# Attention over 64-token blocks: the moves of the probabilities, the lag of the weighted sum, the order of the V copies and products on zeros

## The chip, the cores and the metric

The kernel runs on the 8 cores of one Trainium2 chip; each core takes an eighth of the batch (64 of 512 blocks, 4,096 tokens), with no traffic between cores. The metric is the device time of the slowest core in microseconds (us). Each core has TensorE (PE), VectorE (DVE), ScalarE (ACT), GpSimd (POOL) and SyncE (SP), and 16 DMA engines that serve the queues of SyncE, ScalarE and GpSimd.

## The reference

```python
Q = jnp.einsum('bnd,hdk->bhnk', x, W_Q)      # x: 512 x 64 x 128, 8 heads of 32
K = jnp.einsum('bnd,hdk->bhnk', x, W_K)
V = jnp.einsum('bnd,hdk->bhnk', x, W_V)
scores = jnp.einsum('bhnk,bhmk->bhnm', Q, K) * SCALE
attn = jax.nn.softmax(scores, axis=-1)
ctx = jnp.einsum('bhnm,bhmk->bhnk', attn, V)
ctx = ctx.transpose(0, 2, 1, 3).reshape(x.shape[0], x.shape[1], H * ATT)
res = x @ W_res
return jax.nn.relu(ctx + res)
```

## The kernel before

A core's 4,096 tokens are 32 tiles of 128 (two blocks each) and 16 pairs of tiles. All work goes pair by pair in a pipeline written out by hand: each engine has a function `step(s)`, and `s` runs from 0 to `STEPS - 1`. Every engine works through its instructions in the written order and waits on semaphores.

What happens to pair q:

- x is rounded to fp32r by ScalarE (`round_x`, L514, four steps ahead), and the rest `x_lo` is formed by GpSimd (`rest_x`, L271). Each projection is three products (`three_products`, L296), so keys, queries, V and residual of a pair are six products of 256 columns each.
- Keys and queries are projected by TensorE two steps ahead (in step q - 2) and copied from PSUM by ScalarE (`copy_keys`, `copy_queries`). There is one PSUM bank for keys and one for queries, so `project_keys(q)` waits until the queries of pair q - 1 have been copied (L317).
- In step q TensorE forms the scores in two halves (`first_scores`, `second_scores`, L342), with the keys of pair q + 2 between them. The scores have two banks in all: the first half waits until VectorE has shifted those of the pair before.
- VectorE takes row maxima (L630), subtracts them (L642) and, for pairs 1 to 14 (`DMA_PAIRS`), transposes in 32 x 32 blocks (`turn_blocks`, L660).
- In step q + 1 ScalarE takes the exponential (`exp`, L541).
- The 32 x 32 blocks are then in the wrong partitions. `move_blocks` (L202) puts them right with 16 DMAs from SBUF to SBUF, each of 32 rows. They are issued for a group of two pairs at once, every other step: 10 by SyncE and 6 by GpSimd. Pairs 0 and 15 are transposed by TensorE instead (`transpose`, L401).
- The weighted sum (`attend`, L413, 64 small products) follows in step q + 5 (`LAG`), as TensorE's first work of the step; the last two pairs are exchanged, so that pair 15 comes in step 19 and pair 14 in step 20. Pair 0 comes at the end of step 3.
- V of a pair is projected at the end of the step two before its weighted sum (`project_v`, L363) and copied by ScalarE with four instructions (`copy_v`, L518, L530). There is one V bank: `project_v(q)` waits until V of pair q - 1 has been copied. The residual (`project_res`, L381) is projected one step before the sum.
- VectorE inverts and applies the sums of the probabilities (L666, L671) and adds the residual (L697); ScalarE takes the relu (`finish`, L557); SyncE stores four tiles at a time (`store`, L215), behind its moves.

ScalarE's order in a middle step is: exponential of pair s - 1, relu, rounding of x, four copies of V, keys, queries. GpSimd's is: `x_lo`, then the moves if there are any. Before the first products TensorE multiplies zeros seven times (`WARM_UPS`).

## Time and profile before

| | us |
|---|---|
| median of 3 runs | 124.19 |
| lowest and highest run | 122.91, 130.01 |
| the profiled execution | 123.52 |
| span of its slowest core (core 4) | 121.8 |
| spans of its cores | 117.5 to 121.8 |
| busy on core 4: TensorE | 103.8 (85%) |
| VectorE | 85.2 (70%) |
| ScalarE | 72.6 (60%) |
| GpSimd | 39.0 (32%) |

The profile is of one execution. The span runs from the first to the last instruction of a core, and the execution's own time is 1.7 us longer than the longest span. Mean granted clocks of TensorE lie between 0.917 (core 3) and 0.991 (core 0) of full speed. Busy shares are averages over a start, a middle of equal steps and an end, so the chain of waits and the timelines of single steps say more about what sets the time than the shares do.

### The profile page before, as it was taken

To read this page: it belongs to the slowest core of one execution; us is meant where nothing else is said; L and a number is where in the kernel's file an instruction comes from. 1 tells how busy PE (TensorE), PEld (TensorE's weight loads), DVE (VectorE), ACT (ScalarE), POOL (GpSimd) and SP (SyncE) were. 2 spreads that over 40 slices of the span, in tenths; PEclk is the share of its full clock that TensorE was granted. 3 is DMA by queue.
4 is the path that set the end of the run, shared out by engine and by line. 5 is a ranking of instruction groups with operands and counts; after the bars stand their busy time and mean duration, and the time that the engine had idled before them with its cause. 6 is when DMAs were issued, how large, how long until landed. Compare 5 with 4: busy or idle time off the path is not lost.

```text
span 121.8 us, 5495 instructions; the slowest of 8 cores (117.5 to 121.8 us)
## 1 busy us (share of the span) xinstructions
PE 103.8 (85%) x2455; PEld 90.2 (74%) x2455; DVE 85.2 (70%) x108; ACT 72.6 (60%) x147; POOL 39.0 (32%) x78
## 2 busy tenths in 40 slices
PE   5949696699969999798979899998987699999930
PEld 2538586599859888697969797888886598898820
DVE  0655657869796978796969695969696953944850
ACT  4143337567688393949394939384898155199440
POOL 7238102742094083207420562045003535000000
PEclk9999999985999999999999999999999555799995
DMA  3795000140145036362734273516361738215174
GB/s 104 209 338 211 0 5 5 44 108 25 46 131 178 0 91 176 92 178 66 224 87 153 51 217 85 174 49 197 81 205 27 218 98 268 55 49 172 48 198 103
DMA packets 10663, 14.51 MB, mean 119 GB/s; under 512 B 2320, under 2 KB 7440, under 8 KB 10512
## 3 DMA queue, kind: packets, MB, share of 16 engines
q1 hardware_dynamic: 8960, 11.28, 30.7%
q0 software_dynamic: 1536, 2.76, 8.4%
q8 instruction: 19, 0.31, 1.1%
q10 hardware_dynamic: 144, 0.13, 0.3%
q14 instruction: 4, 0.03, 0.1%
HBM read 2.62 MB, written 4.19 MB: 56 GB/s over the span
## 4 chain that ended last, share of the span: by engine, by line
PE 49%; DVE 18%; issue 12%; ACT 12%; DMA 5%; SPq 1%; POOL 1%; POOLq 0%
PE score_banks L342 14%; PE ctx_banks L431 10%; PE v_bank L305 8%; DVE shifted L642 7%; PE res_bank L305 7%; PE key_bank L305 7%; ACT v_blocks L530 6%; DMA x_in<-x_t 5%; DVE row_max L630 4%; DVE turned L660 4%; ACT out_sb L557 2%; PE query_bank L305 2%; ACT out_sb L563 1%; ACT x_hi L516 1%; DVE out_sb L697 1%
## 5 line engine op out<-in xcount | busy, mean ns | idle before, releaser
L630 DVE TENSOR_REDUCE row_max<-score_banks 128x16 f32<-128x1024 f32 x16 | 19.6, 1225 | 19.6 <-PE score_banks L342 19.6
L209 POOL DMA_DIRECT2D probs_t<-probs x48 | 23.8, 503 | 17.8 <-ACT probs L541 17.8
L541 ACT ACTIVATE probs<-turned 128x1024 f32<-128x1024 f32 x14 | 14.8, 1059 | 23.1 <-DVE turned L660 23.1
L342 PE MATMUL score_banks<-kT,qT 32*64 32x64 f32 x1024 | 23.3, 229 | 4.5 <-DVE shifted L642 3.1
L530 ACT ACTIVATE v_blocks<-v_bank 64x256 f32<-64x256 f32 x60 | 22.9, 381 | 5.4 <-PE v_bank L305 4.8
L342 PEld LDWEIGHTS score_banks<-kT,qT 32*64 32x64 f32 x1024 | 18.8, 137 | 8.9 <-issue 3.2
L275 POOL TENSOR_TENSOR x_lo<-x_in,x_hi 128x256 fp32r<-128x256 f32 x15 | 11.0, 733 | 44.3 <-ACT x_hi L516 44.3
L431 PE MATMUL ctx_banks<-v_blocks,probs_t 128*32 128x66 f32 x960 | 19.1, 237 | 0.0
L431 PEld LDWEIGHTS ctx_banks<-v_blocks,probs_t 128*32 128x32 f32 x960 | 16.5, 120 | 2.0 <-issue 0.4
L660 DVE STREAM_TRANSPOSE turned<-shifted 128x1024 f32<-128x1024 f32 x14 | 17.4, 1246 | 0.5
L642 DVE TENSOR_TENSOR shifted<-score_banks,row_max 128x1024 f32<-128x1024 f32 x14 | 17.1, 1218 | 0.2
L305 PE MATMUL v_bank<-w_lo,x_hi 128*128 128x256 f32 x31 | 10.3, 332 | 3.2 <-ACT v_blocks L530 3.2
L671 DVE TENSOR_TENSOR context_sb<-ctx_banks,inv_sum 128x512 f32<-128x512 f32 x15 | 10.4, 692 | 0.5
L305 PE MATMUL res_bank<-w_lo,x_hi 128*128 128x256 f32 x27 | 8.9, 330 | 1.9 <-DVE out_sb L697 1.9
L305 PE MATMUL key_bank<-x_hi,w_lo 128*128 128x256 f32 x30 | 10.3, 344 | 0.1
L305 PEld LDWEIGHTS v_bank<-w_lo,x_hi 128*128 128x128 f32 x31 | 6.1, 196 | 5.1 <-ACT v_blocks L530 4.8
L305 PE MATMUL query_bank<-x_hi,w_lo 128*128 128x256 f32 x30 | 9.8, 328 | 0.0
L512 ACT ACTIVATE qT<-query_bank 128x512 f32<-128x512 f32 x15 | 8.9, 595 | 1.3 <-PE query_bank L305 1.1
L557 ACT ACTIVATE out_sb<-out_sb 128x512 f32<-128x512 f32 x14 | 8.7, 620 | 1.4 <-DVE out_sb L697 1.3
L697 DVE TENSOR_TENSOR out_sb<-res_bank,context_sb 128x512 f32<-128x512 f32 x13 | 8.9, 684 | 0.4
L507 ACT ACTIVATE kT<-key_bank 128x512 f32<-128x512 f32 x14 | 8.3, 596 | 1.4 <-PE key_bank L305 1.1
L305 PE MATMUL v_bank<-w_hi,x_hi 128*128 128x256 f32 x31 | 9.0, 290 | 0.0
(80 smaller groups left out, 182.8 us busy)
## 6 DMA issues: line engine op xcount, KB each, us to landing
probs_t<-probs SPq DMA_DIRECT2D x60, 64.0 KB
out<-out_sb SPq DMA_DIRECT2D x7, 512.0 KB, 3.8
probs_t<-probs POOLq DMA_DIRECT2D x36, 64.0 KB
x_in<-x_t SPq DMA_DIRECT2D x1, 1024.0 KB, 9.4
x_in<-x_t SPq DMA_DIRECT2D x1, 640.0 KB, 7.3
probs_t<-probs SPq DMA_DIRECT2D x20, 32.0 KB
probs_t<-probs POOLq DMA_DIRECT2D x12, 32.0 KB
w_in<-w_t SPq DMA_DIRECT2D x2, 128.0 KB, 2.8
```

The lines of the kernel that those rows point to most:

```text
L209: eng.dma_start(probs_t[g % 4][to:to + BLOCK, n, u, :, :].rearrange("p u hp k -> p (u hp k)"), probs[g % 2][BLOCK * n:BLOCK * n + BLOCK, c ...
L275: nc.gpsimd.tensor_tensor(x_lo[:, c], x_in[:, c], x_hi[:, c].bitcast(fp32), ALU.subtract).then_inc(x_split, 1)
L305: last = nc.tensor.matmul(psum, stationary, moving, start=(n == 0), stop=(n == 2))
L342: last = nc.tensor.matmul(score[j][N * b:N * b + N, u, 2 * c + i, :], qT[q % 2][rows, c, tok], kT[q % 2][rows, c, tok], start=True, stop=True)
L431: last = nc.tensor.matmul(ctx_of(q, u)[BLOCK * n:BLOCK * n + BLOCK].rearrange("p (j hp) e -> p j hp e", j=2)[:, :, hp, :], probs_t[t // GT ...
L530: last = nc.scalar.activation(v_blocks[q % 3][64 * j:64 * j + 64, :, b, :, j, 0:ATT], v[:, :, j, :, :], ACT.Copy)
L541: nc.scalar.activation(probs[2 * q // GT % 2][:, :, u, :].rearrange("p c u k -> p c (u k)"), turned[q % 2][:, :, :], ACT.Exp, scale=SCALE) ...
L557: nc.scalar.activation(o, o, ACT.Relu).then_inc(finished, 1)
L630: nc.vector.tensor_reduce(out=row_max[q % 2][:, :], in_=score_banks[:, :].rearrange("p (h k) -> p h k", k=N), axis=AX.X, op=ALU.max).then_ ...
L642: last = nc.vector.tensor_tensor(shifted[q % 2][:, :].rearrange("p (kh h k) -> p h kh k", kh=2, h=2 * H), score_banks[:, :].rearrange("p ( ...
L660: nc.vector.transpose(turned[q % 2][:, :, :].rearrange("p c q -> p (c q)"), shifted[q % 2][:, :]).then_inc(turns_made, 1)
L671: nc.vector.tensor_tensor(context_sb[q % 2][:, :, :].rearrange("p u (h k) -> p u h k", h=H), ctx_psum[:, :, :, 0:ATT], inv_sum[q % 2][:, : ...
```

## The change

- `LAG` goes from 5 to 3: the weighted sum of pair q comes in step q + 3, the run has 19 steps instead of 21, and V and the residual of a pair are projected and copied two steps earlier.
- Probabilities are moved pair by pair, in every step from 2 to 15, with 16 DMAs of half the size. SyncE issues 7 of them, ScalarE 4 (behind a wait for its own exponential, and ahead of its copies of keys and queries) and GpSimd 5. In all they are 98, 56 and 70 issues, where there were 80, none and 48. `wait_moved` counts semaphores of each of the three queues, four sets instead of two, and stands ahead of every weighted sum and every exponential from pair 5 on.
- ScalarE copies V first in its step, ahead of the exponential; V of pair 0 is copied a step earlier, behind the exponential of step 2.
- TensorE multiplies zeros (512 columns) 8 times at the start, then 2 times ahead of the first queries, 4 times ahead of the keys of pair 1, 2 times ahead of step 0, and 4 times at the end of each of steps 0, 1 and 2.
- The end is written out anew: V of pairs 13 and 14 is projected inside steps 14 and 15, residuals of pairs 12 and 13 at their ends, and the weighted sums of pairs 13, 15 and 14 remain for steps 16 to 18.

```diff
@@ -50,15 +50,14 @@
     LAST_TILES = [TILES - 2, TILES - 1, TILES - 4, TILES - 3]
-    LAG = 5
+    LAG = 3
     CTX_STEP = [3] + [q + LAG for q in range(PE_FIRST, PAIRS)]
     CTX_STEP[-2:] = CTX_STEP[:-3:-1]
     CTX_PAIR = {s: q for q, s in enumerate(CTX_STEP)}
     STEPS = PAIRS + LAG
     RAMP = LAG + 1
-    SP_BLOCKS, POOL_BLOCKS = range(10), range(10, QB * QB)
+    SP_BLOCKS, ACT_BLOCKS, POOL_BLOCKS = range(7), range(7, 11), range(11, QB * QB)
     X_LOADS = [(0, PAIR), (PAIR, 3 * PAIR), (3 * PAIR, 8 * PAIR), (8 * PAIR, TOKENS)]
-    WARM_UPS = 7
     ctx = ExitStack()
     with ctx:
@@ -129,8 +128,9 @@
         turns_made = sem("turns_made")
         transposed = sem("transposed")
         exped = sem("exped")
-        moved = [sem(f"moved{i}") for i in range(2)]
-        pool_moved = [sem(f"pool_moved{i}") for i in range(2)]
+        moved = [sem(f"moved{i}") for i in range(4)]
+        act_moved = [sem(f"act_moved{i}") for i in range(4)]
+        pool_moved = [sem(f"pool_moved{i}") for i in range(4)]
         v_projected = sem("v_projected")
         v_copied = sem("v_copied")
         res_projected = sem("res_projected")
@@ -169,7 +169,7 @@
         def on_scores(q):
-            return q == LAST_PAIRS[0] - 2
+            return LAG > 3 and q == LAST_PAIRS[0] - 2
         def last_res(t):
@@ -189,26 +189,23 @@
             return sum(i not in DMA_TILES for i in range(t + 1))
-        def wait_moved(eng, t):
-
-            uses = len(range(t // GT, DMA_TILES.start // GT - 1, -2))
-            eng.wait_ge(moved[t // GT % 2], uses * 16 * len(SP_BLOCKS))
-            eng.wait_ge(pool_moved[t // GT % 2], uses * 16 * len(POOL_BLOCKS))
-
-        def first_of_group(q):
-
-            return 2 * q % GT == 0 or q == DMA_PAIRS.start
-
-        def move_blocks(eng, g, blocks, done):
-
-            u = slice(max(DMA_TILES.start - g * GT, 0), min(DMA_TILES.stop - g * GT, GT))
+        def wait_moved(eng, q):
+
+            uses = 16 * len(range(q, 0, -4))
+            eng.wait_ge(moved[q % 4], uses * len(SP_BLOCKS))
+            eng.wait_ge(act_moved[q % 4], uses * len(ACT_BLOCKS))
+            eng.wait_ge(pool_moved[q % 4], uses * len(POOL_BLOCKS))
+
+        def move_blocks(eng, q, blocks, done):
+
+            u = slice(2 * q % GT, 2 * q % GT + 2)
             for i in blocks:
                 n, c = i // QB, i % QB
                 kh, j = c // 2, c % 2
                 to = BLOCK * (2 * j + kh)
-                eng.dma_start(probs_t[g % 4][to:to + BLOCK, n, u, :, :].rearrange("p u hp k -> p (u hp k)"),
-                              probs[g % 2][BLOCK * n:BLOCK * n + BLOCK, c, u, :].rearrange(
-                                  "p u k -> p (u k)")).then_inc(done[g % 2], 16)
+                eng.dma_start(probs_t[q // 2 % 4][to:to + BLOCK, n, u, :, :].rearrange("p u hp k -> p (u hp k)"),
+                              probs[q // 2 % 2][BLOCK * n:BLOCK * n + BLOCK, c, u, :].rearrange(
+                                  "p u k -> p (u k)")).then_inc(done[q % 4], 16)
         @block.sync
         def _(sp):
@@ -220,10 +217,10 @@
                 sp.dma_start(rows, out_sb[i][:, u:u + tiles, :]).then_inc(stored[i], 16)
             def step(s):
-                if s - 1 in DMA_PAIRS and (s % 2 == 0 or s == DMA_PAIRS.stop):
+                if s - 1 in DMA_PAIRS:
                     sp.wait_ge(exped, s)
-                    move_blocks(sp, (s - 1) // 2, SP_BLOCKS, moved)
+                    move_blocks(sp, s - 1, SP_BLOCKS, moved)
                 done = CTX_PAIR.get(s, LAST)
                 if done % 2 == 1 and done < LAST_PAIRS[0]:
                     store(2 * done - 2, GT, finished, done + 1)
@@ -278,10 +275,10 @@
             def step(s):
                 if s + 4 < PAIRS:
                     rest_x(s + 4)
-                if s - 1 in DMA_PAIRS and (s % 2 == 0 or s == DMA_PAIRS.stop):
+                if s - 1 in DMA_PAIRS:
                     pool.wait_ge(exped, s)
-                    move_blocks(pool, (s - 1) // 2, POOL_BLOCKS, pool_moved)
+                    move_blocks(pool, s - 1, POOL_BLOCKS, pool_moved)
             set_zeros()
             rest_x(1)
@@ -329,6 +326,11 @@
                     last = three_products(query_psum(q)[:, c, :], slice(F + c * 128, F + c * 128 + 128), columns(q),
                                           False)
                 last.then_inc(queries_projected, 1)
+
+            def keep_busy(n, bank):
+
+                for _ in range(n):
+                    nc.tensor.matmul(bank, zeros[:, 0:128], zeros[:, :], start=True, stop=True)
             def score_rows(q, i):
@@ -424,8 +426,8 @@
                         pe.wait_ge(exped, PAIRS)
                     pe.wait_ge(v_copied, q + 1)
-                if q in DMA_PAIRS and t % 2 == 0 and first_of_group(q):
-                    wait_moved(pe, t)
+                if q in DMA_PAIRS and u == 0:
+                    wait_moved(pe, q)
                 for hp in range(HP):
                     for n in range(QB):
                         last = nc.tensor.matmul(
@@ -450,7 +452,7 @@
                         if s + 2 < PAIRS:
                             project_keys(s + 2)
                         else:
-                            project_v(CTX_PAIR[s + 2])
+                            project_v(s - 1)
                     second_scores(s)
                 if s - 1 in range(PE_FIRST):
                     transpose(2 * s - 2)
@@ -463,37 +465,40 @@
                     if s == 0:
                         project_keys(s + 2)
                     project_queries(s + 2)
+                if s == 0:
+                    keep_busy(4, ctx_banks[:, 0:512])
                 if s < RAMP:
                     context(s)
-                if s == LAST + 2:
+                if s in (1, 2):
+
+                    pe.wait_ge(exped, 1)
+                    keep_busy(4, ctx_banks[:, 0:512])
+                if s == LAST + 1:
                     transpose(TILES - 2)
                     transpose(TILES - 1)
-                if s == LAST + 1:
-
-                    project_res(CTX_PAIR[s])
                 if CTX_PAIR.get(s + 2, 0) not in (0,) + LAST_PAIRS and s not in (LAST - 1, LAST):
                     project_v(CTX_PAIR[s + 2])
-                if s == LAST + 2:
-
-                    for q in LAST_PAIRS:
-                        project_v(q)
-
-                if s < LAST and CTX_PAIR.get(s + 1, 0) > 0:
+                if s == LAST + 1:
+
+                    project_v(LAST)
+                if s <= LAST and CTX_PAIR.get(s + 1, 0) > 0:
                     project_res(CTX_PAIR[s + 1])
-                if s > LAST + 1 and CTX_PAIR[s] not in LAST_PAIRS:
-                    project_res(CTX_PAIR[s])
                 if s == STEPS - 1:
                     for t in LAST_TILES:
                         project_last_res(t)
+            spare = ctx_banks[:, 0:512]
             pe.wait_ge(zeros_set, 1)
-            for _ in range(WARM_UPS):
-                nc.tensor.matmul(v_bank[:, :], zeros[:, 0:128], zeros[:, :], start=True, stop=True)
-            for q in range(2):
-                project_keys(q)
-                project_queries(q)
+            keep_busy(8, spare)
+            project_keys(0)
+            keep_busy(2, spare)
+            project_queries(0)
+            keep_busy(4, spare)
+            project_keys(1)
+            project_queries(1)
+            keep_busy(2, spare)
             for s in range(STEPS):
                 step(s)
@@ -534,9 +539,9 @@
             def exp(q):
                 act.wait_ge(turns_made, q - DMA_PAIRS.start + 1)
-                if 2 * q % GT == 0 and q - 3 in DMA_PAIRS:
-
-                    wait_moved(act, 2 * q - 2 * GT)
+                if q - 4 in DMA_PAIRS:
+
+                    wait_moved(act, q - 4)
                 u = slice(2 * q % GT, 2 * q % GT + 2)
                 nc.scalar.activation(probs[2 * q // GT % 2][:, :, u, :].rearrange("p c u k -> p c (u k)"),
                                      turned[q % 2][:, :, :], ACT.Exp, scale=SCALE).then_inc(exped, 1)
@@ -564,26 +569,28 @@
             def step(s):
-                early_v = s == RAMP - 1 or s >= LAST - 1
-                if early_v and CTX_PAIR.get(s + 1, LAST) not in LAST_PAIRS:
+                if s >= CTX_STEP[0] and CTX_PAIR.get(s + 1, LAST) not in LAST_PAIRS:
                     copy_v(CTX_PAIR[s + 1])
-                if s == LAST + 3:
-                    for q in LAST_PAIRS:
-                        copy_v(q)
+                if s == LAST + 1:
+                    copy_v(LAST - 1)
+                if s == LAST + 2:
+                    copy_v(LAST)
                 if s - 1 in range(PE_FIRST):
                     exp_turned_by_pe(s - 1)
                 if s - 1 in DMA_PAIRS:
                     exp(s - 1)
-                if s == CTX_STEP[0]:
+                if s == CTX_STEP[0] - 1:
                     copy_v(0)
-                if s == LAST + 2:
+                if s == LAST + 1:
                     exp_turned_by_pe(LAST)
                 if CTX_PAIR.get(s - 1, LAST) not in LAST_PAIRS:
                     finish(CTX_PAIR[s - 1])
                 if s + 4 < PAIRS:
                     round_x(s + 4)
-                if not early_v and CTX_PAIR.get(s + 1, 0) > 0:
-                    copy_v(CTX_PAIR[s + 1])
+                if s - 1 in DMA_PAIRS:
+
+                    act.wait_ge(exped, s)
+                    move_blocks(act, s - 1, ACT_BLOCKS, act_moved)
                 if s + 2 < PAIRS:
                     copy_keys(s + 2)
                     copy_queries(s + 2)
@@ -719,8 +726,7 @@
                 contexts = CTX_PAIR.get(s, LAST) < LAST
                 if contexts and s >= RAMP:
-                    if s != LAST + 1:
-                        context(s)
+                    context(s)
                     if s >= LAST:
                         add_residual(CTX_PAIR[s])
                 if s < PAIRS:
@@ -729,9 +735,6 @@
                     add_residual(CTX_PAIR[s])
                 if s < PAIRS:
                     shift(s)
-                    if s == LAST:
-
-                        context(s + 1)
                     if s in DMA_PAIRS:
                         turn_blocks(s)
                 if contexts and s < RAMP:
```

## Rows read from the trace of the kernel before

**Rows 1.** The page: the granted clock in 40 slices of the span.

```profile
PEclk9999999985999999999999999999999555799995
```

**Rows 2.** The chain of waits, whole span: start us, length us, what.

```profile
20.91 0.67 PE score_banks L342 x32
...
46.32 1.26 DVE turned L660
...
51.00 0.98 PE v_bank L305 x6
51.98 0.72 PE res_bank L305 x6
52.70 1.07 PE ctx_banks L431 x64
53.76 0.62 PE score_banks L342 x32
54.39 0.90 PE key_bank L305 x6
55.29 0.67 PE score_banks L342 x32
...
58.97 1.26 DVE turned L660
...
97.23 1.92 PE ctx_banks L431 x64
```

**Rows 3.** ScalarE's timeline, one step: start, length, operation, count, idle before.

```profile
53.74 1.06 ACT L541 ACTIVATE probs<-turned 128x1024 f32<-128x1024 f32 x1 [1.69 <-DVE turned L660]
54.71 0.62 ACT L557 ACTIVATE out_sb<-out_sb 128x512 f32<-128x512 f32 x1
55.23 0.40 ACT L516 ACTIVATE x_hi<-x_in 128x256 fp32r<-128x256 f32 x1
55.53 1.55 ACT L530 ACTIVATE v_blocks<-v_bank 64x256 f32<-64x256 f32 x4
57.11 0.60 ACT L507 ACTIVATE kT<-key_bank 128x512 f32<-128x512 f32 x1
57.61 0.59 ACT L512 ACTIVATE qT<-query_bank 128x512 f32<-128x512 f32 x1
```

**Rows 4.** Timeline of ScalarE and its queue in the first 3 us.

```profile
0.81 0.40 ACTq L592 DMA_DIRECT2D x_in<-x_t  x1
1.24 1.28 ACT L516 ACT_TABLE_LOAD   x1 [1.24 <-PEq L775]
```

**Rows 5.** The moves' line: issue time ns min/median/max on SyncE's queue.

```profile
L209 SPq DMA_DIRECT2D probs_t<-probs x80: 507/592/1772, 21.6 to 107.5; - x80
```

**Rows 6.** SyncE's timeline, one group of moves and the store behind it.

```profile
54.83 7.70 SPq L209 DMA_DIRECT2D probs_t<-probs  x10
62.57 0.58 SPq L220 DMA_DIRECT2D out<-out_sb  x1
```

**Rows 7.** TensorE's timeline at the start: the seven products on zeros.

```profile
1.27 3.17 PE L493 MATMUL v_bank<-zeros 128*128 128x512 bf16 x7 [1.27 <-DVE zeros L741]
```

**Rows 8.** VectorE's timeline: maxima of pair 3, of one middle pair with its shift, of pair 15.

```profile
26.52 1.23 DVE L630 TENSOR_REDUCE row_max<-score_banks 128x16 f32<-128x1024 f32 x1 [1.16 <-PE score_banks L342]
...
55.98 1.23 DVE L630 TENSOR_REDUCE row_max<-score_banks 128x16 f32<-128x1024 f32 x1 [1.17 <-PE score_banks L342]
57.12 0.68 DVE L697 TENSOR_TENSOR out_sb<-res_bank,context_sb 128x512 f32<-128x512 f32 x1
57.72 1.22 DVE L642 TENSOR_TENSOR shifted<-score_banks,row_max 128x1024 f32<-128x1024 f32 x1
...
102.92 1.22 DVE L630 TENSOR_REDUCE row_max<-score_banks 128x16 f32<-128x1024 f32 x1 [1.89 <-PE score_banks L342]
```

**Rows 9.** The page's DMA issues: count, KB each, us to landing.

```profile
out<-out_sb SPq DMA_DIRECT2D x7, 512.0 KB, 3.8
```

**Rows 10.** TensorE's timeline near the end: the last weighted sum.

```profile
113.95 1.14 PE L431 MATMUL ctx_banks<-v_blocks,probs_t 128*32 128x66 f32 x64
```

## The prediction

> **What bounds the kernel now.** I read the clock slices of the page first: apart from slices 10 and 32 to 35 TensorE has its full clock [rows 1]. Then the chain of waits over the middle of the run, where the transposes of two steps apart start at 46.32 and 58.97, so a step takes 6.33 [rows 2]. TensorE's own work in a step is weighted sum 1.07, first scores 0.62, keys 0.90, second scores 0.67, queries 0.90 (six products, as the keys), V and residual 0.72 each (six of one shape): 5.60. Some 0.7 us is left, and the chain shows where it goes: TensorE waits ahead of V's products (51.00) for ScalarE's copy of the previous V, which stands in ScalarE's order behind the exponential, which waits for VectorE's transpose [rows 2]. On ScalarE's own timeline the exponential comes after 1.69 us of idling, then relu, rounding of x, four copies of V, keys and queries, without a pause [rows 3]. So the loop is: scores, maxima, shift, transpose, exponential, V copies, V products.
>
> **The steady step after the change.** V is copied ahead of the exponential, into those 1.69 us, so that wait goes. What is late next? TensorE alone would need 5.60. VectorE's loop (maximum 1.14, residual 0.60, shift 1.25, then 0.14 to first scores 0.62, keys 0.90, second scores 0.67 and 0.02) is 5.34 [rows 2]. But ScalarE gets four DMA issues a step, behind a wait for its own exponential and ahead of the copies of keys and queries. Two rows price one. While the only issue of ScalarE's queue runs (0.40), nothing starts there: its table load begins at 1.24, 0.03 after the issue's end [rows 4], so an issue holds ScalarE's in-order stream. A move of probabilities takes SyncE's queue 592 ns at the median, 507 at least [rows 5], and in series, gaps and long ones included, 7.70/10 = 0.77 [rows 6]. The number of rows moved (32) stays, only their length halves, so I leave the price. Four cost between 4 x 0.63 = 2.5 (median and a gap of 0.04) and 3.1 us; I take 0.68 each, 2.72, nearer the median, since the queue pauses between its fours.
>
> ScalarE's cycle is then: V copies 1.58, exponential 1.06 and 0.03, four issues 2.72 (relu and rounding run beside them) and 0.03, keys 0.50, queries 0.55 [rows 3]: 6.47 (6.25 to 6.85). That is above TensorE's 5.60 and VectorE's 5.34. TensorE has to wait for it, because keys two steps on (`project_keys`) need the copied queries of one step on. So **the steady step is no shorter than before; its bound moves from a chain through V to ScalarE's issue time.** Before, SyncE and GpSimd alone moved, and neither bound anything.
>
> **The other queues.** SyncE: 14 moves and a store in two steps, 14 x 0.74 + 0.58 = 10.9 of 12.9 us; it fits. Its store waits for the relu of the next step, with the next seven moves behind it: they start some 1.1 us later every other step. GpSimd: 0.73 for x_lo and 5 x 0.5 per step, 3.2 of 6.5, five instead of three on average; it waits for the rounding, which stands ahead of ScalarE's issues. `wait_moved` now guards a sum three steps on. From the start of a ScalarE step the exponential ends at 2.67; on store steps the moves are issued from 3.8 to 8.7 us and land by 11.7 if a landing takes 3 us, below the 3.8 of a store eight times as large [rows 9]. TensorE is free for that sum at 10.5, and need not begin it before 11.3, since its keys wait for ScalarE anyway: it is up to 0.4 late in every other step, and maxima and V's products lie some 2 us ahead of ScalarE's need. Cost on the path: 0; if ScalarE's cycle were short, this would be the next bound (rival A).
>
> **The ramp.** (a) Two 512-column products stand right ahead of the first scores: seven took 3.17 us at half clock, 0.43 each, so 0.21 at full clock [rows 7], +0.43. The eighth ahead of the keys, the two ahead of the queries and the four behind them lie in TensorE's wait for x; the fours in steps 0 to 2 in its wait for VectorE: nothing. (b) Step 2. V of pair 0 is ready 0.72 after the second scores (21.58 + 0.72 + 0.43 = 22.7) and is copied right there; then four issues from 22.8 to 25.5, keys and queries until 26.6; keys of step 3 follow at 26.65 and reach VectorE's maximum 0.91 + 0.69 later, at 28.25, against 26.52 [rows 2, 8]. So +1.73 with (a). From there on the ScalarE cycle rules, where steps 3 to 5 were shorter than 6.33 before.
>
> **The end.** Maximum 13 comes at 28.25 + 10 x 6.47 = 92.95. In step 14 V of pair 13 needs the copy of V 12: one cycle, plus 1.58 and 0.72 in place of keys 0.91: +7.85, 100.8. Step 15: exponential, issues, V copies: 1.09 + 2.72 + 1.58 = 5.4, **106.2, against 102.92** [rows 8]. The drain has three weighted sums instead of five, and the last one starts later than maximum 15 by: 4.27 (maximum, residual, shift, transpose) + 1.09 + 2.72 + V copies 1.58 + two exponentials 1.1 (of 512 columns each, as the copies of keys and queries) + relu 0.52 + V copies 1.58 + 0.05 + the sum before it 0.92, all from maximum 14, less 5.4: 8.45, against 113.95 - 102.92 = 11.03 [rows 8, 10]. Last sum at 114.65; from it to the end 121.8 - 113.95 = 7.85 as before: 122.5.
>
> (c) Clock. Half clock fell here between 94.8 and 105, where the sums took 1.92 instead of 1.07 [rows 1, 2]. Steps 14 to 18 now hold longer waits for ScalarE. If all of the two last sums and last twelve products fell under it, that costs 0.85 x 2 + 0.7 and some 1 us in steps 14 and 15, 3.4; at best nothing, and the ramp's own drop (slice 10) may go, a gain of about 1. I take +1.0 between -1 and 3.4. Span 123.5. The profiled execution ran 123.52 with a span of 121.8, 1.7 outside it: **125.2 us**, 1.4% above that execution and 0.8% above the median of 124.19. Nearer than 2% a measurement here does not tell from no change.
>
> **Rivals.**
> A, ScalarE's issues cost little, or lie beside its copies: then TensorE bounds. With issues at nothing its cycle is 4.4 (relu and rounding then count); at 0.40, the one issue seen on that queue, 5.5. Period 5.65, or 5.9 through the late moves: the maxima, shift and transpose 4.27, exponential 1.06, wait for the store 1.1, moves 4.9, landing 3, and 3.3 from the sum to the next maximum are 17.6 for three steps. Start 27.5, ten steps of 5.8, then 6.2 + 5, tail 7.5, end 7.85, clock and outside 2.7: **115 (113 to 117)**. For it: ScalarE was idle 1.69 a step. Against: rows 4 and 5. The rule that gives it: the Trainium skill, "DMA: Bandwidth & Descriptors", section "Issuing engines are not separate DMA queues", says that issuing on several engines saves only the sequencer's issue time, usually small next to the transfer. Here the trace disagrees on "small": ten moves need 7.70 us of issuing, and the DMA engines stand far below full load.
> B, slower: ScalarE's stream does not run ahead of its arithmetic, so the issues begin when rounding starts, 1.49 us after the exponential's start instead of 1.09 (at 55.23, against 53.74 + 1.09) [rows 3], and the long issues (0.77) come too: 6.47 + 0.4 + 0.36 = 7.2. Eleven times 0.75 plus 1.5 in step 2: **about 135; from a cycle of 6.6 on, with the clock's 1 us, it is slower than 2%.** For it: one issue of ten on SyncE is long. Against: relu starts before the exponential ends, so at least one instruction is dispatched ahead.
> C, the moves bind at three steps: needs a landing above 5 us; then each store step costs 1 us, six of them, 131. Counted with B. That the change does nothing is excluded: the order changes in every step.
>
> **Chances.** Forecast (cycle 6.25 to 6.85, own range 121.5 to 130.5) 0.48; A 0.33; B and C 0.19. Within the forecast two thirds lie within 2% (121.7 to 126.7), a third above. Faster by over 2%: 0.33. Within: 0.32. Slower: 0.35. The range takes in the forecast and most of A, and leaves out B's upper part: 113.5 to 130.5.
>
> **What would show it.** Right: ScalarE without idle in the middle, four issues of about 0.6 between exponential and keys copy, TensorE waiting ahead of keys for the queries' copy, steps of 6.3 to 6.8 from step 3 on, maximum 15 near 106. Wrong: steps of 5.6 to 5.9 with ScalarE idling (A), issues starting only at the rounding (B), weighted sums waiting for DMA (C). The forecast fails most easily on the price of a ScalarE issue: each 0.1 us of it is 0.4 a step and 5 us in all.

## The result, and the profile after the change

The changed kernel takes **132.99 us** (median of 4 runs, 131.38 to 133.21) against 124.82 for the kernel before, measured beside it: ratio **1.072 (95% interval 1.050 to 1.094)**, slower by 7%. The ratio compares the fast executions of each kernel alone, so it is not the quotient of the two medians. The forecast was 125.2 with a range up to 130.5; the time lies above the range. The profiled execution ran 133.07 with a span of 131.3 on core 0, 1.8 outside it.

The page of the changed kernel: granted clock, the chain that ended last (by engine, then its first lines), and the moves in its list of DMA issues (count, KB each, us to landing).

```profile
PEclk9999999999689999999999999999999955558689
...
PE 32%; ACT 30%; ACTq 16%; DVE 9%; issue 8%; DMA 3%; DVEq 0%
...
probs_t<-probs SPq DMA_DIRECT2D x98, 32.0 KB, 2.3
probs_t<-probs POOLq DMA_DIRECT2D x70, 32.0 KB, 2.0
probs_t<-probs ACTq DMA_DIRECT2D x56, 32.0 KB, 2.2
```

ScalarE and its DMA queue (ACTq) now hold 46% of the chain. The moves land in 2.0 to 2.3 us, so the late-landing rival C is out. The clock falls to half at the end, as in [rows 1], and in two slices between a quarter and a third of the way, somewhat later than before.

ScalarE's timeline in one middle step, core 0 (columns as in [rows 3]):

```profile
57.72 1.06 ACT L546 ACTIVATE probs<-turned 128x1024 f32<-128x1024 f32 x1
58.69 0.62 ACT L562 ACTIVATE out_sb<-out_sb 128x512 f32<-128x512 f32 x1
58.81 0.51 ACTq L206 DMA_DIRECT2D probs_t<-probs  x1
59.21 0.40 ACT L521 ACTIVATE x_hi<-x_in 128x256 fp32r<-128x256 f32 x1
59.36 2.18 ACTq L206 DMA_DIRECT2D probs_t<-probs  x3
61.64 0.60 ACT L512 ACTIVATE kT<-key_bank 128x512 f32<-128x512 f32 x1 [2.03 <-issue]
62.14 0.59 ACT L517 ACTIVATE qT<-query_bank 128x512 f32<-128x512 f32 x1
62.61 1.56 ACT L535 ACTIVATE v_blocks<-v_bank 64x256 f32<-64x256 f32 x4
64.20 1.06 ACT L546 ACTIVATE probs<-turned 128x1024 f32<-128x1024 f32 x1
```

The 1.69 us of idling ahead of the exponential [rows 3] are gone. In their place the copy of the keys waits 2.03 us, and all of that lies under the four issues: it starts 0.10 after the last of them ends. From one exponential to the next it is 6.48. This is the cycle of ScalarE that was forecast.

What was not: VectorE's maxima (L637), of pairs 3 and 4, then of pairs 13 and 14, core 0. In brackets stands VectorE's idle time before each.

```profile
28.21 1.22 DVE L637 TENSOR_REDUCE row_max<-score_banks 128x16 f32<-128x1024 f32 x1 [2.56 <-PE score_banks L344]
39.45 1.23 DVE L637 TENSOR_REDUCE row_max<-score_banks 128x16 f32<-128x1024 f32 x1 [1.16 <-PE score_banks L344]
...
97.60 1.23 DVE L637 TENSOR_REDUCE row_max<-score_banks 128x16 f32<-128x1024 f32 x1 [1.04 <-PE score_banks L344]
...
105.29 1.23 DVE L637 TENSOR_REDUCE row_max<-score_banks 128x16 f32<-128x1024 f32 x1 [2.59 <-PE score_banks L344]
```

Maximum 3 is where it was forecast (28.25). Then one single step takes 11.24 us. From maximum 4 to 13 nine steps take 58.15, 6.46 each. The chain of waits over the long step, core 0 (start, length, what):

```profile
28.21 1.24 DVE row_max L637
...
29.47 1.24 DVE shifted L649
...
30.73 1.25 DVE turned L667
31.97 0.15 DVE inv_sum L673
...
32.15 0.70 DVE context_sb L678
...
32.95 0.70 DVE out_sb L704
...
33.69 1.65 PE res_bank L302 x6
35.35 1.89 PE ctx_banks L433 x64
37.23 0.62 PE score_banks L344 x32
37.85 0.91 PE key_bank L302 x6
...
```

Not one piece of it is ScalarE's. The residual product of pair 1 needs the bank that VectorE reads when it adds the residual of pair 0 (L704), and that addition stands behind maximum, shift, transpose and scaling. The sum of pair 1, the scores, the keys and the second scores stand behind the residual on TensorE. Residual and sum run at half clock: 1.65 and 1.89 for the 0.72 and 1.07 of [rows 2]. At the end of the kernel the same wait comes back, with the columns of the chain again:

```profile
106.43 0.69 DVE out_sb L704
...
107.17 1.65 PE res_bank L302 x6
108.82 1.92 PE ctx_banks L433 x64
...
113.38 1.06 PE score_banks L344 x32
```

Maximum 14 is at 105.29 and maximum 15, behind the last of these rows, at 114.51: 9.22 us where 5.4 were forecast. This wait is not new. The kernel before has it in the same step, here VectorE's maximum 14 and TensorE's first residual product, core 4:

```profile
93.70 1.22 DVE L630 TENSOR_REDUCE row_max<-score_banks 128x16 f32<-128x1024 f32 x1 [1.04 <-PE score_banks L342]
...
95.58 0.58 PE L305 MATMUL res_bank<-w_lo,x_hi 128*128 128x256 f32 x1 [1.94 <-DVE out_sb L697]
```

Its maximum 15 is at 102.92 [rows 8], 9.22 later, the same length. All eight of its cores wait 1.94 or 1.95 there, and the step takes 6.14 to 9.22, the short ones at full clock. The change did not bring this loss; it left it in place.

### The profile page after: what moved, and what is told of

Read it like the earlier page. It is cut to its first block, busy times and chain, and to the rows that moved or that the text cites. A ratio compares the mean times of both kernels' runs of the same rounds, so it can differ in the third digit from the quotient of the medians.

```text
span 131.3 us, 5650 instructions; the slowest of 8 cores (124.4 to 131.3 us)
## 1 busy us (share of the span) xinstructions
PE 111.5 (85%) x2473; PEld 94.5 (72%) x2476; DVE 84.3 (64%) x108; ACT 71.7 (55%) x147; POOL 49.9 (38%) x100
## 4 chain that ended last, share of the span: by engine, by line
PE 32%; ACT 30%; ACTq 16%; DVE 9%; issue 8%; DMA 3%; DVEq 0%
ACTq L206 15%; ACT v_blocks L535 12%; ACT probs L546 7%; PE score_banks L344 7%; PE ctx_banks L433 6%; PE res_bank L302 4%; PE v_bank L302 4%; ACT qT L517 4%; ACT out_sb L562 4%; PE key_bank L302 4%; DMA w_in<-w_t 3%; PE ctx_banks L333 2%; DVE row_max L637 2%; DVE turned L667 2%; DVE shifted L649 2%
## 5 line engine op out<-in xcount | busy, mean ns | idle before, releaser
L206 POOL DMA_DIRECT2D probs_t<-probs x70 | 34.6, 501 | 14.1 <-ACT probs L546 14.1
L637 DVE TENSOR_REDUCE row_max<-score_banks 128x16 f32<-128x1024 f32 x16 | 19.6, 1225 | 24.3 <-PE score_banks L344 24.3
L433 PE MATMUL ctx_banks<-v_blocks,probs_t 128*32 128x66 f32 x960 | 20.5, 247 | 0.8 <-issue 0.8
L433 PEld LDWEIGHTS ctx_banks<-v_blocks,probs_t 128*32 128x32 f32 x960 | 17.9, 126 | 3.0 <-issue 1.8
L302 PE MATMUL res_bank<-w_lo,x_hi 128*128 128x256 f32 x29 | 10.5, 362 | 6.8 <-DVE out_sb L704 6.8
L302 PEld LDWEIGHTS res_bank<-w_lo,x_hi 128*128 128x128 f32 x29 | 6.2, 213 | 9.2 <-DVE out_sb L704 9.0
L302 PE MATMUL v_bank<-w_lo,x_hi 128*128 128x256 f32 x31 | 9.6, 309 | 1.5 <-ACT v_blocks L535 1.5
L704 DVE TENSOR_TENSOR out_sb<-res_bank,context_sb 128x512 f32<-128x512 f32 x14 | 9.6, 684 | 0.3
L333 PE MATMUL ctx_banks<-zeros 128*128 128x512 bf16 x25 | 8.3, 461 | 1.7 <-DVE zeros L744 1.3
L521 ACT ACTIVATE x_hi<-x_in 128x256 fp32r<-128x256 f32 x16 | 6.4, 406 | 5.5 <-DMA x_in<-x_t 5.5
```

The lines of the kernel that those rows point to most:

```text
L206: eng.dma_start(probs_t[q // 2 % 4][to:to + BLOCK, n, u, :, :].rearrange("p u hp k -> p (u hp k)"), probs[q // 2 % 2][BLOCK * n:BLOCK * n ...
L302: last = nc.tensor.matmul(psum, stationary, moving, start=(n == 0), stop=(n == 2))
L333: nc.tensor.matmul(bank, zeros[:, 0:128], zeros[:, :], start=True, stop=True)
L433: last = nc.tensor.matmul(ctx_of(q, u)[BLOCK * n:BLOCK * n + BLOCK].rearrange("p (j hp) e -> p j hp e", j=2)[:, :, hp, :], probs_t[t // GT ...
L637: nc.vector.tensor_reduce(out=row_max[q % 2][:, :], in_=score_banks[:, :].rearrange("p (h k) -> p h k", k=N), axis=AX.X, op=ALU.max).then_ ...
```

## The experiments

Theory after the result: three things are added to the old loop, the issues of ScalarE, the wait for the residual's bank (the products `project_res` behind VectorE's `add_residual`), and the sum that at a lag of three follows the one before it within a step. Rivals: the zeros' effect on the clock; the moves pair by pair as such. Each group of four ran on one chip beside its own runs of the kernel before: 123.65 for e1 to e4 and 123.83 for e5 to e8 (one chip), 124.23 for e9 to e12 (another); for these last there is no ratio with an interval. The changed kernel's own runs stood beside 124.82, so a difference to its 132.99 compares runs taken at different times.

**e1: the changed kernel without ScalarE's moves.** SyncE issues 7, GpSimd 9.

```diff
-    SP_BLOCKS, ACT_BLOCKS, POOL_BLOCKS = range(7), range(7, 11), range(11, QB * QB)
+    SP_BLOCKS, POOL_BLOCKS = range(7), range(7, QB * QB)
```

> The changed kernel with ScalarE's four moves of each step given to GpSimd (SyncE 7, GpSimd 9). Theory 1 (two loops stand side by side in the middle: ScalarE's cycle of about 6.47 us with its four issues, and a loop of 6.14 through the residual: VectorE adds the residual, only then TensorE may form the next one, then weighted sum, scores, keys, scores, maxima): the middle step falls to 6.14, not lower; M4 to M13 shrinks from 58.2 to 55.3 us on the slowest core, the tail by 2.5, in all 127 +- 1.5. Theory 2 (ScalarE's issues alone make up the loss): the step falls to TensorE's own 5.6, in all 119 to 121.

129.66 us (127.95 to 130.29), ratio 1.049 (1.035 to 1.062): 3.3 less than the changed kernel's 132.99, or 2.9 by the two ratios. Theory 2 is out, and the 127 of theory 1 was too low by more than its 1.5. Maximum 3 comes at 27.44 instead of 28.21, but the middle steps don't fall to TensorE's own 5.60. VectorE's timeline, core 0:

```profile
58.36 1.22 DVE L631 TENSOR_REDUCE row_max<-score_banks 128x16 f32<-128x1024 f32 x1 [1.03 <-PE score_banks L342]
59.50 0.68 DVE L698 TENSOR_TENSOR out_sb<-res_bank,context_sb 128x512 f32<-128x512 f32 x1
...
64.50 1.23 DVE L631 TENSOR_REDUCE row_max<-score_banks 128x16 f32<-128x1024 f32 x1 [1.03 <-PE score_banks L342]
```

and TensorE's residual in between:

```profile
60.24 0.38 PE L300 MATMUL res_bank<-w_lo,x_hi 128*128 128x256 f32 x1 [0.32 <-DVE out_sb L698]
```

The step is 6.14, to 0.01 the same on all eight cores in most middle steps. It is a loop of its own: maximum 1.14, addition 0.68, residual 0.72 and some 0.2 of handing over, sum 1.07, scores 0.62, keys 0.90, scores 0.67, some 0.1: 6.1. TensorE idles 0.32 in it, ahead of the residual.

**e2: the changed kernel with every residual from pair 1 on behind the second scores of the step that holds its weighted sum**, so that nothing but queries and V stands behind it; in step 15 the addition moves behind the maximum.

```diff
                     second_scores(s)
+                    if s >= RAMP:
+                        project_res(CTX_PAIR[s])
...
-                if s <= LAST and CTX_PAIR.get(s + 1, 0) > 0:
-                    project_res(CTX_PAIR[s + 1])
```

> The changed kernel with the residual of a pair formed behind the second scores of its own step (behind the weighted sum in step 16) instead of at the end of the step before, and in step 15 added behind the maxima. Theory 1: the middle stays at ScalarE's 6.2 to 6.5, the step from maximum 3 to maximum 4 shrinks from 11.2 to 8 or 9, the two steps from maximum 13 to 15 from 17 to 13 on the slowest core: 127 +- 1.5. Theory 2: nothing moves by more than 1 us (132 to 133).

129.36 us (128.48 to 133.46), ratio 1.046 (1.036 to 1.057). The long step is 8.04 us on all eight cores, not 11.2; the step from maximum 14 to 15 is 5.5 to 6.2 on six of them. The middle steps average 6.3 to 6.6, since ScalarE's four issues still bind there: on all eight cores the keys of several middle steps start 0.10 us after the end of the queries' copy, with TensorE idle before them for up to 1.0 on seven cores and once for 2.3 on core 4. The profile marks this idle time only as "issue".

**e3: both edits together.**

> Both edits together. Theory 1: only with both loops gone does the middle step reach TensorE's or VectorE's own 5.6 to 5.9, 9 steps x 0.7 less than now; with ramp and end 118 to 121, clearly more than the two gains of the single edits in the middle added up (0.3 and 0 a step). Theory 2: the same as without ScalarE's moves alone.

128.28 us (126.99 to 129.25), ratio 1.039 (1.029 to 1.050), far above the 118 to 121 expected. Undisturbed steps fall to 5.55, so the two bounds lay one behind the other. But the kernel is still slower than before, and the step after maximum 3 is still 8.04. TensorE's second weighted sum, core 0 (the first starts at 28.75):

```profile
31.95 1.14 PE L431 MATMUL ctx_banks<-v_blocks,probs_t 128*32 128x66 f32 x64 [1.17 <-DVE context_sb L674]
```

The second weighted sum waits until VectorE has scaled the first out of the same banks, and that scaling stands behind pair 3's maximum, shift and transpose. Maximum to end of transpose 3.8, scaling 0.9, sum, scores, keys and scores 3.3: 8.0. With a lag of five no sum stands in steps 4 and 5.

And now the moves bind. SyncE's queue and the weighted sum of step 15, core 0:

```profile
91.03 0.58 SPq L215 DMA_DIRECT2D out<-out_sb  x1
91.65 10.99 SPq L204 DMA_DIRECT2D probs_t<-probs  x14
...
99.75 1.14 PE L431 MATMUL ctx_banks<-v_blocks,probs_t 128*32 128x66 f32 x64 [2.77 <-DMA probs_t<-probs]
```

From one store to the next SyncE needs 11.66 us and two steps of 5.56 take 11.1, so its queue falls behind. In step 15 TensorE waits 1.5 to 3.0 for moves to land, on all eight cores; the changed kernel, with its longer steps, has no such wait on any.

**e4: the kernel before with V copied first in every step, nothing else.**

```diff
-                early_v = s == RAMP - 1 or s >= LAST - 1
+                early_v = s >= RAMP - 1
```

> The kernel before with one edit: ScalarE copies V ahead of the exponential in every step from 5 on. Theory 1: the residual loop of 6.14 is there as well, masked by V's wait; the step falls from 6.33 to 6.14, 8 x 0.19 = 1.5 us, 123. The forecast's reading (V's wait is all that stands between 6.33 and 5.6): 5.65 to 5.8 a step, 119.

121.87 us (121.42 to 122.56), ratio 0.984 (0.976 to 0.993): a gain below 2%, though the interval leaves out 1. The steps go from 6.33 to 6.14. So this part of the change gains a little, and the residual's loop takes the rest: 0.19 a step instead of the 0.7 that V's wait seemed worth. The kernel before shows why, on core 4: TensorE waits for V's copies 0.69 in one step and 0.32 in the next, and the steps are 6.50 and 6.14 in turn. Only the longer ones could shrink, and 6.33 was the mean of both.

**e5: e4 with the residuals late as in e2.**

> The kernel before (lag 5, moves in groups on two queues) with V copied first and the residual of a pair formed behind the second scores of its own step, added behind the maxima in step 15 too. Theory 1 (V's wait and the residual loop both gone, no issues on ScalarE): middle steps 5.55 us as VectorE and the scores allow, against 6.14 with V first alone, and no wait of 1.94 us in step 14: 121.9 - 8 x 0.55 - 1.9 = 116 +- 1.5. Rival (the loops that the changed kernel showed do not bind at lag 5): 121 to 122.

**116.40 us** (115.40 to 117.49), ratio **0.935 (0.918 to 0.953)**. VectorE's maxima, core 6, are now 5.56 apart, with 0.46 of idling instead of 1.03 in e4:

```profile
54.82 1.23 DVE L630 TENSOR_REDUCE row_max<-score_banks 128x16 f32<-128x1024 f32 x1 [0.46 <-PE score_banks L342]
...
60.38 1.22 DVE L630 TENSOR_REDUCE row_max<-score_banks 128x16 f32<-128x1024 f32 x1 [0.46 <-PE score_banks L342]
```

That is TensorE's own work of a step, 5.60 by the sum in the prediction, and it holds on all eight cores. e5 against e3 also prices the lag, together with its written-out end, the moves pair by pair and the zeros: both run undisturbed steps of 5.56, and they lie 11.9 us apart. On core 0 of each: from maximum 0 to 6 37.1 against 30.3, from 6 to 14 47.4 against 44.5, the last step 8.1 against 5.4; the shorter drain of the lag of three (15.8 against 19.2 from maximum 15 to the end of the span) gives back only 3.4. The 8.1 holds the wait of 2.77 for the moves. In the middle core 0 of e3 also has 3.5 in four pauses of TensorE that the trace gives no cause for.

**e7: e4 with the moves pair by pair, still at a lag of five, SyncE 7 and GpSimd 9.** (e6 and e12 add ScalarE's share to it, so it comes first.)

> The same, but ScalarE's four given to GpSimd (SyncE 7, GpSimd 9 of half the size, every step). Theory 1: moving pair by pair costs nothing by itself at lag 5, as SyncE has 10.9 us of work in 12.3 and GpSimd 5.2 in 6.14: 122 +- 1, and the distance to no_act_moves (129.7, lag 3 with the same queues) is what lag 3 with its written-out end costs. Rival (more and smaller moves cost through the DMA engines): 124 or more.

121.95 us (121.57 to 124.45), ratio 0.987 (0.969 to 1.004): e4's time. Twice as many moves of half the length cost nothing here. Between e7 and e1 stands the lag with its written-out end (and the zeros): +7.7 us.

**e6: e7 with four of the moves on ScalarE, as in the change.**

```diff
-    SP_BLOCKS, POOL_BLOCKS = range(10), range(10, QB * QB)
+    SP_BLOCKS, ACT_BLOCKS, POOL_BLOCKS = range(7), range(7, 11), range(11, QB * QB)
...
+                if s - 1 in DMA_PAIRS:
+                    act.wait_ge(exped, s)
+                    move_blocks(act, s - 1, ACT_BLOCKS, act_moved)
```

> The kernel before, lag 5, with V copied first and the moves pair by pair as in the changed kernel: SyncE 7, ScalarE 4, GpSimd 5. Theory 1: ScalarE's cycle of 6.2 to 6.6 with its issues lengthens the steps from 6.14 to 6.2-6.5, from step 2 on instead of 4.9-5.6 in steps 3 to 5: +2 to +3 in the ramp, up to +3 in the middle, about 125 to 127. Rival (the lag of 3 is what costs, not the issues): within 1 us of V first alone, 122.

130.64 us (129.49 to 132.20), ratio 1.048 (1.029 to 1.067): four issues a step cost 8.7 us against e7 (7.6 by the two ratios), more than expected. ScalarE's timeline, core 4:

```profile
44.33 1.06 ACT L539 ACTIVATE probs<-turned 128x1024 f32<-128x1024 f32 x1
...
45.42 2.96 ACTq L207 DMA_DIRECT2D probs_t<-probs  x4
48.48 0.60 ACT L505 ACTIVATE kT<-key_bank 128x512 f32<-128x512 f32 x1 [2.79 <-issue]
...
51.04 1.06 ACT L539 ACTIVATE probs<-turned 128x1024 f32<-128x1024 f32 x1
```

Four issues 2.96, cycle 6.71. TensorE waits for them through the copy of the queries, here ahead of the keys in step 6, core 4:

```profile
42.26 0.59 ACT L510 ACTIVATE qT<-query_bank 128x512 f32<-128x512 f32 x1
...
42.95 0.36 PE L303 MATMUL key_bank<-x_hi,w_lo 128*128 128x256 f32 x1 [1.55 <-issue]
```

The keys start 0.10 after the copy's end, and so they do behind 0.80, 0.48 and 0.43 of idling in other steps of this core. This is the wait that the prediction named. By the medians over the cores of e7 and e6, maxima 3 to 6 take 16.3 and 18.8, maxima 6 to 13 43.9 and 46.1, and the last two steps 13.7 and 15.3.

**e12: the same with two moves on ScalarE (7, 2 and 7).**

> Lag 5, V first, moves pair by pair, with 2 instead of 4 issues on ScalarE (SyncE 7, ScalarE 2, GpSimd 7). Theory 1 (ScalarE's cycle decides, 1.3 us shorter with two issues: 5.1 to 5.3, under the residual loop of 6.14): the middle stays at 6.14, and only the ramp, whose steps are 4.9, loses 0.3 a step: 122 to 124, far less than half of the 8.7 us that four cost. Rival (each issue costs its time wherever it stands): half of 8.7, 126.

123.49 us (121.52 to 124.14), 1.5 above e7's median and within the scatter of both (e7: 121.57 to 124.45). ScalarE's timeline, core 0:

```profile
56.33 0.62 ACTq L207 DMA_DIRECT2D probs_t<-probs  x1
57.05 0.60 ACT L505 ACTIVATE kT<-key_bank 128x512 f32<-128x512 f32 x1 [0.47 <-PE score_banks L340]
...
60.83 1.06 ACT L539 ACTIVATE probs<-turned 128x1024 f32<-128x1024 f32 x1 [1.11 <-DVE turned L662]
```

Here ScalarE waits 1.11 for VectorE again, and the middle step is 6.14. None, two and four issues: 121.95, 123.49, 130.64. The rival's 126 is out, and the three fit a cost that sets in when ScalarE's cycle passes the loop's 6.14.

**e8: the changed kernel with only the eight first products on zeros.**

> The changed kernel without the added products on zeros: 8 at the start remain, the 2, 4, 2 among the first projections and the 4 in each of steps 0 to 2 are taken out. Theory 1: they cost 0.4 us ahead of the first scores and save a late or lost full clock on some cores (0 to 2 us on the slowest core): 132 to 134. Rival (they are a main cost of the change): 129 or less.

132.11 us (130.54 to 133.51), ratio 1.070 (1.054 to 1.085); the other zeros move the time by no more than its scatter. They do move the clock. Busy times, then granted clock, DMA share and GB/s of core 5 from 10 to 31 us; first the changed kernel:

```profile
10.00:31.00 21.00, 20.08 (x411) 15.86 (x410) 13.39 (x13) 11.76 (x24) 7.11 (x13) 1.00 0.26 86
```

and e8:

```profile
10.00:31.00 21.00, 18.33 (x325) 16.36 (x317) 11.76 (x10) 11.58 (x24) 7.83 (x14) 0.81 0.16 51
```

With the zeros the clock is 1.00 on all eight cores there, without them 0.81 to 0.92 on six. The Trainium skill, "TensorE: Matmul & The Clock Gate", section "Why this matters for your kernels", advises against idle gaps between bursts of products, since the throughput drops after them; the trace agrees on the clock. The full clock gained no time. By the medians over the cores, the way from maximum 0 to maximum 4 takes 27.4 with the added zeros and 27.8 without, and maximum 0 itself comes at 12.1 and 11.2.

**e9: the changed kernel, residual 1 alone moved late (to behind the second scores of step 4).**

> The changed kernel with one residual moved: that of pair 1, from the end of step 3, where it waits 1.96 us for VectorE's addition of pair 0, to behind the second scores of step 4. Theory 1 (this wait opens the gap in step 3 and brings half clock with it): maximum 3 to maximum 4 8.05 us instead of 9.75 to 11.2, in all -1.7 to -3 against the changed kernel (133): 130 to 131.5. Rival (the gap is filled by the next wait, no net gain): 132.5 or more.

130.19 us (128.66 to 131.90), where 130 to 131.5 was expected. VectorE's maxima, core 3:

```profile
29.37 1.22 DVE L639 TENSOR_REDUCE row_max<-score_banks 128x16 f32<-128x1024 f32 x1 [2.51 <-PE score_banks L344]
...
37.41 1.23 DVE L639 TENSOR_REDUCE row_max<-score_banks 128x16 f32<-128x1024 f32 x1 [1.17 <-PE score_banks L344]
```

The step is 8.04 on all eight cores. So the long step is made up thus: 8.04 from the second sum's wait, 9.74 with the residual ahead of it (core 3 of the changed kernel and others in e10), 11.2 where half clock comes on top.

**e10: the changed kernel, residuals 12 and 13 alone moved late.**

> The changed kernel with the residuals of pairs 12 and 13 moved: to behind the second scores of step 15 and behind the weighted sum of step 16, and pair 12 added behind the maxima of step 15. Theory 1 (the wait of 1.94 us in step 14, in series with the sum, scores and V of step 15): maximum 14 to 15 5.5 to 6 us instead of 7.6 to 9.2, in all -1.7 to -3: 130 to 131.5. Rival: 132.5 or more.

130.18 us (129.44 to 130.40), where 130 to 131.5 was expected. VectorE's maxima 14 and 15, core 0:

```profile
103.09 1.22 DVE L639 TENSOR_REDUCE row_max<-score_banks 128x16 f32<-128x1024 f32 x1 [3.57 <-PE score_banks L344]
...
109.14 1.22 DVE L639 TENSOR_REDUCE row_max<-score_banks 128x16 f32<-128x1024 f32 x1 [0.95 <-PE score_banks L344]
```

The step from maximum 14 to 15 is 6.05 here, 5.46 on core 7, the one at full clock almost throughout, and 6.9 to 7.3 on the other six, above the 5.5 to 6 expected. So the 5.4 of the prediction holds at full clock, once the residual is out of the way. e9 and e10 each give 2.8; e2, which has both and the middle, 3.6. They don't add; that ScalarE's issues take up what the other edit frees fits the waits for the queries' copy in e2, but no run separates it.

**e11: e5 with the changed kernel's products on zeros, and four more at the ends of steps 4 and 5.**

> The kernel before with V copied first and the residual late (116.4), plus the products on zeros of the changed kernel and four more at the ends of steps 4 and 5. If idle gaps between the first stages are what brings half clock there, steps 4 and 5 lose their 1 to 2 us of half clock on the cores that have it, and the slowest core gains about 1: 115.5. Rival (they only delay the first scores by 0.4 us): 116.8.

**115.99 us** (115.50 to 117.67) beside 124.23. The clock of core 7 from 10 to 31 us:

```profile
10.00:31.00 21.00, 20.49 (x442) 16.33 (x440) 14.62 (x15) 11.62 (x23) 6.67 (x11) 1.00 0.23 80
```

1.00 on all eight cores, 0.84 to 1.00 in e5; the spans lie between 111.8 and 114.1 instead of 109.6 and 115.3. The difference to e5's median, 0.4, is below what these runs can tell. e5 and e11 beat both kernels.

## Why the prediction was wrong

The sum was made for a span of 123.5; core 0 had 131.3. By its own steps:

- **The price of an issue, 0.68: right.** Mean on core 0 0.681, median 0.615; means of 0.62 to 0.68 on the others. The Trainium skill, "DMA: Bandwidth & Descriptors", section "Issuing engines are not separate DMA queues", has the time of initiating a DMA usually small next to the DMA itself. The trace disagrees: one issue of 0.68 is nearly a third of the 2.2 us from issue to landing. Four in series took 2.7, and e6 against e7 puts 8.7 us on them.
- **Maximum 3 at 28.25: right (28.21), the two terms in it too.**
- **"From there on the ScalarE cycle rules": wrong for the first step.** It is 11.24, not 6.47: +4.8. The prediction let TensorE wait for ScalarE alone and left out two waits for VectorE that a lag of three brings: sum 1 behind the scaling of sum 0 (e3, e9: 8.04), residual 1 behind the addition of residual 0 (1.7), both behind maximum, shift and transpose of pair 3. Half clock then adds 1.5, on seven of the eight cores.
- **The cycle of 6.47 in the middle: right on ScalarE, but TensorE did not wait for it as forecast, and that its steps average 6.46 is luck.** The forecast had the keys wait for the queries' copy. On core 0 they start 0.23 us or more after its end in every step from 4 to 13, and TensorE never idles ahead of them; only four cores show this wait in the middle, of at most 0.26. On core 0 the exponentials of pairs 4 and 13 start at 43.72 and 103.60, nine cycles of 6.65 without a pause; 6.4 to 6.6 on the other cores. The maxima are often 6.14 apart: TensorE runs on the residual's loop while it has slack against ScalarE. Pauses of its own of 0.71 and 1.40 us (step 8.05, to maximum 10) fall into that slack and are not lost, and what slack it has gained is paid back in step 14, where V waits 1.48 for V's copies. So maxima 4 to 13 are 6.46 apart on core 0, by the loop of 6.14 and the pauses, and 6.20 on core 1; it is maximum 14 that ScalarE's queue sets.
- **"TensorE alone 5.60, VectorE's loop 5.34": wrong as a floor.** Both sums hold, but a third loop, through VectorE's addition and `project_res`, is 6.14. Rival A with its 5.65 to 5.9 could not have come out: without a single issue on ScalarE the step is 6.14 (e1, e4, e7).
- **Step 14, 7.85: right (7.69). Step 15, 5.4: mis-sized, 9.22, +3.8.** ScalarE's part was right (e10: 5.46 at full clock), but residual 12 waits 1.95 for the addition, and sum, scores, V and scores follow it in series at half clock. The prediction quotes a row of this very chain of the kernel before (the sum of 1.92 at 97.23), but only for its half clock; the wait ahead of it did not enter the sum.
- **The tail, 8.45: 9.31, +0.9**; the last pair of sums waits 2.04 for V's copies, and the sum before it runs at half clock (1.99). From the last sum's start to the end it is 7.4, not 7.85.
- **The clock's +1.0** was laid on as a lump. Its true cost sits inside the three terms above, since half clock lies on the very pieces that stand in series (105.3 to 119.0 on core 0).

4.8 + 3.8 + 0.9 - 0.2 (middle and step 14) - 0.4 (the end) - 1.0 (the clock, already in) = 7.9, against 7.8 missing. The moves landing in time, the free cost of halving them and the zeros at no cost held. The time came out near rival B's 135, but B's cause was not it: the first issue starts 0.03 after the exponential's end, as assumed. Left open are the pauses of TensorE without a cause in the trace, and how the price of the lag splits between the lag itself and the end written out for it.

## What to carry to other kernels

List every loop through a single-buffered bank, not only the two engines' sums: here maximum, addition, residual product, sum, scores, keys, scores was the real floor, and moving one product behind the scores was worth 5.5 us on top of the 1.8 that came from freeing V. Look for such a wait in the trace of the kernel before, ahead of every step that the forecast shortens. In these runs DMA issues on a compute engine cost little while that engine's cycle, issues included, was below the loop that rules, and much above it. A shorter lag between producer and consumer brings consumers into the ramp, where their release stands behind the longest VectorE work; look at the first step that holds two of them. It also brings the landing of moves nearer to the path, as step 15 of e3 shows.

## What the runs showed of the hardware

- An issue of one 32 KB move on ScalarE's queue takes 0.61 us at the median and up to 1.77 on core 0; the cycle with that one was 7.37 instead of 6.45.
- TensorE has pauses that the profile marks as "issue", without a releaser. Those ahead of the keys (in e6, core 4, up to 1.55) are waits for the queries' copy: the keys start 0.10 after its end. Those ahead of scores (1.40 on core 0 of the changed kernel, 0.55 to 1.04 on core 0 of e3) follow no such event, and no run here isolates their cause.
- The clock fell to half (1.2 GHz of 2.4) right at the end of the 1.96 us in which TensorE waited for residual 1, at 33.7 on core 0. Waiting for an engine there cost twice: 2.0 as a wait, and 1.5 as slower products on the chain. Core 3 had the same wait of 1.96 and kept the full clock.
